# The same instructions in another order of calls on all five engines

## The diff under test

The calls are the same, with one wait more (on `xn2_lo_ready`, in `last_hidden_chunk`); their order differs on all engines. In the front and the tail many calls move by one or a few places. The slot function is cut at another point of the cycle, and its inner order is new. In the tail `last_hidden_chunk` moves ahead of `hidden(23, 1)`, and the calls of `silu` move. The core of the diff:

```diff
 TensorE, last_hidden_chunk
+                pe.wait_ge(sig("xn2_lo_ready"), 2 * ITEMS)
                 pe.wait_ge(sig("attn_done"), ITEMS)
 TensorE, slot(s); after: each line from apply_expert on only while s < 23
-                attention(s - 2)
-                output(s - 4, 4)
-                output(s - 4, 5)
-                output(s - 4, 6)
-                output(s - 4, 7)
-                if group_of(s) is not None:
-                    apply_expert(group_of(s))
-                hidden(s - 3, 0)
-                hidden(s - 3, 1)
-                keys(s - 1)
-                queries(s - 1)
-                hidden(s - 3, 2)
-                hidden(s - 3, 3)
-                keys_by_token(s - 1)
-                output(s - 3, 0)
-                output(s - 3, 1)
-                key_sums(s - 1)
-                output(s - 3, 2)
-                context(s - 1)
-                hidden(s - 3, 4)
-                hidden(s - 3, 5)
-                mixing(s - 1)
-                output(s - 3, 3)
-                queries_by_feature(s - 1)
-                hidden(s - 3, 6)
-                hidden(s - 3, 7)
+                hidden(s - 3, 5)
+                output(s - 3, 2)
+                output(s - 3, 3)
+                context(s - 1)
+                hidden(s - 3, 6)
+                queries_by_feature(s - 1)
+                mixing(s - 1)
+                hidden(s - 3, 7)
+                    apply_expert(group_of(s + 1))
+                    attention(s - 1)
+                    output(s - 3, 4)
+                    output(s - 3, 5)
+                    hidden(s - 2, 0)
+                    hidden(s - 2, 1)
+                    output(s - 3, 6)
+                    output(s - 3, 7)
+                    hidden(s - 2, 2)
+                    keys(s)
+                    hidden(s - 2, 3)
+                    queries(s)
+                    hidden(s - 2, 4)
+                    keys_by_token(s)
+                    output(s - 2, 0)
+                    output(s - 2, 1)
+                    key_sums(s)
...
 TensorE, tail
             hidden(23, 0)
+            output(22, 6)
+            last_hidden_chunk()
             hidden(23, 1)
-            output(22, 6)
...
             last_output_chunks(0)
-            last_hidden_chunk()
...
 ScalarE, slot(s)
-                slope(s - 4, 6)
+                if s > 10:
+                    queries_by_feature(s - 2)
+                hidden_input(s - 3)
                 slope(s - 4, 7)
-                hidden_input(s - 3)
+                slope(s - 3, 0)
                 if s > 4:
                     attention_input(s - 1)
-                slope(s - 3, 0)
                 slope(s - 3, 1)
...
 GpSimd, slot(s)
+                if s > 10:
+                    low_part(s - 4, 1)
+                if s > 10:
+                    deviations2(s - 3)
+                if s > 10:
+                    move_rows(s - 1, 2)
+                if s > 10:
+                    deviations1(s - 1)
                 move_rows(s, 0)
                 move_rows(s, 1)
+                if s > 10:
+                    scale_queries(s - 2)
+                if s > 10:
+                    move_rows(s - 1, 3)
...
                 low_part(s - 3, 0)
-                low_part(s - 3, 1)
-                deviations2(s - 2)
-                move_rows(s, 2)
-                move_rows(s, 3)
-                deviations1(s)
-                scale_queries(s - 1)
```

More of the change, by code:

```diff
@@ L702, in _ @@
             normalised_tiles(3, 0)
+            hidden(0, 0)
             context(2)
-            hidden(0, 0)
+            hidden(0, 1)
+            mixing(2)
             normalised_tiles(3, 1)
-            mixing(2)
-            hidden(0, 1)
+            hidden(0, 2)
+            hidden(0, 3)
             logits(3)
             queries_by_feature(2)
+            output(0, 0)
+            hidden(0, 4)
+            attention(2)
             value_bias(3)
-            hidden(0, 2)
-            output(0, 0)
@@ L713, in _ @@
-            hidden(0, 3)
+            output(0, 1)
             ranks()
-            attention(2)
-            hidden(0, 4)
+            keys(3)
             hidden(0, 5)
-            keys(3)
-            output(0, 1)
+            output_bias(3)
             output(0, 2)
             output(0, 3)
-            output_bias(3)
             hidden(0, 6)
+            queries(3)
+            output(0, 4)
             hidden(0, 7)
-            output(0, 4)
             output(0, 5)
+            hidden(1, 0)
@@ L727, in _ @@
+            hidden(1, 1)
             output(0, 6)
             output(0, 7)
-            queries(3)
+            hidden(1, 2)
             keys_by_token(3)
[L731 to L735, removed]
             output(1, 0)
             output(1, 1)
+            hidden(1, 3)
+            key_sums(3)
+            hidden(1, 4)
             output(1, 2)
-            hidden(1, 4)
-            hidden(1, 5)
+            queries_by_feature(3)
@@ L741, in _ @@
             context(3)
             output(1, 3)
+            hidden(1, 5)
             mixing(3)
-            queries_by_feature(3)
             hidden(1, 6)
+            value_bias(4)
+            attention(3)
             hidden(1, 7)
-            attention(3)
             output(1, 4)
             output(1, 5)
+            hidden(2, 0)
+            hidden(2, 1)
             output(1, 6)
             output(1, 7)
-            hidden(2, 0)
-            hidden(2, 1)
+            hidden(2, 2)
             keys(4)
-            value_bias(4)
@@ L756, in _ @@
             queries(4)
-            hidden(2, 2)
+            output(2, 0)
             hidden(2, 3)
-            output(2, 0)
+            keys_by_token(4)
             output(2, 1)
+            output_bias(4)
             output(2, 2)
+            key_sums(4)
             hidden(2, 4)
+            output(2, 3)
+            context(4)
             hidden(2, 5)
-            output(2, 3)
-            keys_by_token(4)
-            output_bias(4)
+            queries_by_feature(4)
             hidden(2, 6)
+            mixing(4)
@@ L768, in _ @@
             hidden(2, 7)
-            key_sums(4)
+            attention(4)
             output(2, 4)
             output(2, 5)
-            context(4)
-            queries_by_feature(4)
+            output(2, 6)
+            output(2, 7)
+            value_bias(5)
             hidden(3, 0)
             hidden(3, 1)
-            mixing(4)
-            output(2, 6)
-            output(2, 7)
+            queries(5)
             hidden(3, 2)
-            value_bias(5)
-            attention(4)
+            keys(5)
@@ L782, in _ @@
+            output(3, 0)
             hidden(3, 3)
             output_bias(5)
-            output(3, 0)
             hidden(3, 4)
-            keys(5)
-            queries(5)
             output(3, 1)
@@ L799, in _ @@
             attention(5)
-            queries(6)
-            keys(6)
             output(3, 4)
             output(3, 5)
+            hidden(4, 0)
             output(3, 6)
+            hidden(4, 1)
             output(3, 7)
+            keys(6)
+            output(4, 0)
+            queries(6)
             keys_by_token(6)
-            hidden(4, 0)
-            hidden(4, 1)
-            key_sums(6)
             hidden(4, 2)
             hidden(4, 3)
+            output(4, 1)
+            key_sums(6)
+            hidden(4, 4)
+            output(4, 2)
+            hidden(4, 5)
             context(6)
[L813 to L816, removed]
+            output(4, 3)
+            queries_by_feature(6)
+            hidden(4, 6)
+            output(4, 4)
             mixing(6)
-            output(4, 2)
-            output(4, 3)
-            hidden(4, 6)
             hidden(4, 7)
-            queries_by_feature(6)
-            output(4, 4)
             output(4, 5)
@@ L829, in _ @@
             hidden(5, 1)
+            keys(7)
+            queries(7)
             hidden(5, 2)
-            keys(7)
             hidden(5, 3)
-            queries(7)
+            keys_by_token(7)
             output(5, 0)
-            keys_by_token(7)
-            hidden(5, 4)
             output(5, 1)
             key_sums(7)
+            output(5, 2)
+            hidden(5, 4)
             hidden(5, 5)
+            context(7)
+            output(5, 3)
+            queries_by_feature(7)
             hidden(5, 6)
[L841 to L844, removed]
             mixing(7)
+            output(5, 4)
+            attention(7)
+            output(5, 5)
             hidden(5, 7)
-            attention(7)
+            keys(8)
             queries(8)
-            keys(8)
-            output(5, 4)
-            output(5, 5)
             output(5, 6)
@@ L890, in slot @@
+            output(6, 4)
+            output(6, 5)
+            hidden(7, 0)
+            hidden(7, 1)
+            output(6, 6)
+            output(6, 7)
+            hidden(7, 2)
+            keys(9)
+            hidden(7, 3)
+            queries(9)
+            hidden(7, 4)
+            keys_by_token(9)
```

(227 more changed lines are left out.)

373 lines of the change are left out of this document (180 added, 193 removed).

## What the kernel has to compute

```python
for i in range(DEPTH):                        # 6 layers
    xn = layernorm(x, ln1_w[i], ln1_b[i])
    q, k, v = heads(xn @ wq[i]), heads(xn @ wk[i]), heads(xn @ wv[i])
    q = softmax(q, axis=-1)                   # over the 16 features of a head
    k = softmax(k, axis=-2)                   # over the tokens
    context = einsum('bhnd,bhne->bhde', k, v)
    x = einsum('bhnd,bhde->bhne', q, context) @ wo[i] + bo[i] + x
    xn = layernorm(x, ln2_w[i], ln2_b[i])
    x = leaky_relu(xn @ w1[i]) @ w2[i] + x    # 128 -> 512 -> 128
# beside it, on the normalised input:
g = silu(y_of_best_expert * its_probability)
return x_in + s * g                           # s: what the six layers give
```

## Where the time went without the edit

| | |
|---|---|
| time, median of 3 runs | 591.29 us (590.0 to 592.04) |
| span of the execution in the profile | 588.1 us |
| TensorE busy, matmuls | 574.6 us (98%) |
| TensorE busy, weight loads | 512.2 us (87%) |
| VectorE busy | 488.7 us (83%) |
| ScalarE busy | 434.7 us (74%) |
| GpSimd busy | 326.8 us (56%) |
| TensorE busy from 0 to 10 us and from 10 to 20 us | 7.98 and 8.24 us |
| TensorE busy from 580 us to the end (8.10 us) | 4.63 us |
| granted TensorE clock | 1.000 |

### Profiler output for the unedited kernel

The page is one execution under the profiler, slowest core; times in us unless marked ns, Lnnn a source line. Parts: engine busy times, 40 slices in busy tenths (PEclk is TensorE's granted clock), DMA queues, the critical chain, the costliest instruction groups (busy, mean ns, idle before and its releaser), DMA issues.

```text
span 588.1 us, 12233 instructions
## 1 busy us (share of the span) xinstructions
PE 574.6 (98%) x4157; PEld 512.2 (87%) x4157; DVE 488.7 (83%) x831; ACT 434.7 (74%) x764; POOL 326.8 (56%) x396
## 2 busy tenths in 40 slices
PE   7999999999999999999999999999999999999997
PEld 7899888888978989889889898898898898888887
DVE  4887898979878888889889888888898788788675
ACT  2679595875876877868868768768778687687762
POOL 6897145656853863441451542433524767877663
PEclk9999999999999999999999999999999999999999
DMA  8409242323323344445444435445452442432202
GB/s 268 120 12 327 75 161 82 128 91 124 130 86 118 104 130 144 120 132 164 124 136 156 128 127 164 110 154 151 113 164 68 120 148 83 126 130 62 79 37 108
DMA packets 75374, 73.57 MB, mean 125 GB/s; under 512 B 27312, under 2 KB 65584, under 8 KB 75312
## 3 DMA queue, kind: packets, MB, share of 16 engines
q1 hardware_dynamic: 72688, 68.51, 37.1%
q0 software_dynamic: 2048, 4.20, 2.4%
q10 hardware_dynamic: 576, 0.09, 0.1%
HBM read 40.26 MB, written 32.51 MB: 124 GB/s over the span
## 4 chain that ended last, share of the span: by engine, by line
PE 75%; POOL 8%; issue 5%; DVE 4%; DMA 3%; ACT 3%; SPq 1%; another core or an unknown queue 0%; ACTq 0%; DVEq 0%; POOLq 0%
PE psY L538 24%; PE psH L432 6%; PE psT L580 6%; PE psH L433 6%; PE psH L434 6%; PE psS L612 6%; PE psM L592 6%; PE psT L427 5%; PE psT L646 5%; PE psS L481 2%; POOL gate L2130 1%; POOL qsm L2176 1%; DMA turned<-through 1%; POOL gate L2111 1%; POOL rstd L2079 1%
## 5 line engine op out<-in xcount | busy, mean ns | idle before, releaser
L538 PE MATMUL psY<-w_all,hid 128*128 128x128 f32 x1504 | 183.4, 275 | 1.5 <-DVE hid L1599 0.8
L538 PEld LDWEIGHTS psY<-w_all,hid 128*128 128x128 f32 x1504 | 177.0, 192 | 4.9 <-issue 2.3
L1599 DVE TENSOR_TENSOR hid<-psH,hsl 128x512 f32<-128x512 f32 x191 | 126.9, 678 | 17.5 <-ACT hsl L990 16.3
L990 ACT ACTIVATE hsl<-psH 128x512 f32<-128x512 f32 x191 | 108.1, 591 | 36.4 <-PE psH L434 32.7
L2176 POOL TENSOR_TENSOR qsm<-qe,qrec 128x1024 f32<-128x1024 f32 x24 | 46.5, 1938 | 107.9 <-DVE qrec L1675 107.9
L2154 POOL TENSOR_TENSOR xn_lo<-xn,xn_hi 128x512 fp32r<-128x512 f32 x48 | 60.7, 1285 | 66.7 <-ACT xn_hi L1062 65.2
L432 PE MATMUL psH<-xn_hi,w_hi 128*128 128x512 f32 x191 | 85.7, 449 | 1.0 <-DVE hid L1599 1.0
L1028 ACT ACTIVATE xh<-X,shift,rstd 128x128 f32<-128x128 f32 x188 | 77.0, 483 | 7.5 <-POOL shift L2083 7.2
L433 PE MATMUL psH<-xn_hi,w_lo 128*128 128x512 f32 x191 | 75.6, 396 | 0.0
L434 PE MATMUL psH<-xn_lo,w_hi 128*128 128x512 f32 x191 | 75.3, 394 | 0.0
L2079 POOL TENSOR_TENSOR rstd<-veps,minus_half 128x8 f32<-128x8 f32 x44 | 73.3, 1666 | 0.0
(11 more groups left out here) (163 smaller groups left out, 997.5 us busy)
## 6 DMA issues: line engine op xcount, KB each, us to landing
through<-turn SPq DMA_DIRECT2D x22, 512.0 KB
turn<-through SPq DMA_DIRECT2D x88, 128.0 KB
through<-blocks SPq DMA_DIRECT2D x20, 512.0 KB
turned<-through SPq DMA_DIRECT2D x80, 128.0 KB
wb<-expert_rows SPq DMA_DIRECT2D x40, 128.0 KB, 2.0
sorted_x<-blocks SPq DMA_DIRECT2D x5, 512.0 KB, 5.5
xs_xsT<-sorted_x SPq DMA_DIRECT2D x40, 64.0 KB, 2.4
sorted_y<-ys SPq DMA_DIRECT2D x10, 256.0 KB, 2.4
```

The lines of the kernel that those rows point to most:

```text
L538: last = nc.tensor.matmul(tile(psY, t), tile(hid[:, c, :], t), w2_all[:, n // NBATCH, c, :], start=(c == 0 and t == 0), stop=(c == NC - 1) ...
L990: nc.scalar.activation(hsl[:, i % 2, :], psH[:, i % 2, :], ACT.Copy, scale=SLOPE) \
L1599: nc.vector.tensor_tensor(hid[:, i % NC, :], psH[:, i % 2, :], hsl[:, i % 2, :], ALU.max) \
```

## Measured

New time over old: 1.0044, so close to no change.

The changed kernel takes 592.4 us (median of 17 runs, 592.07 to 596.69) against 590.56 us (17 runs, 589.51 to 592.69) before. The two medians stand at 1.0031; over all executions the ratio is 1.0044, 95% interval 1.0026 to 1.0062. It is a little slower.

The account below looks back on a forecast made before the run. The prediction took TensorE to bound the kernel, busy in 574.6 of 588.1 us. From 591.3 us it took off 3.5 us won back and added 1 us of new waits: 588.8 us, range 584.5 to 593.5 us.

Parts of the forecast that it names:

- There a new order has nothing to take out; it can only open a stall: In the steady slots, where TensorE never waits (40.00 of 40.00 us busy), reordering the same instructions gains nothing and may add waits.
- the sum of their matmuls: The nine slots between attention products at 229.86 and 436.43 us take 22.95 us each, said to equal their matmuls' total.
- 3 to 4 us back in front: Of some 6 us TensorE idle between the ends, mostly before 240 us, plus short hidden waits, 3 to 4 us return.
- 0.2 to 0.4 us in each of some four slots: Slots without an expert group: attention waits for a 1.03 us copy behind about 0.9 us of products, losing about 1 us.
- The ends barely change: TensorE's idle 3.8 us in the first 20 us and about 3.5 us in the last 8 us stay nearly the same.
- The strongest way to end slower: Shorter distance from queries to their transposes: TensorE waits 0.3 us in each of 14 slots, 4 us, no front gain: 595 us.

## Afterwards

### Why the prediction failed

The prediction said 588.8 us, faster; measured were 592.4 us, slower. The time lies inside the range of 584.5 to 593.5 us, the direction is wrong.

**Main cause of the measured outcome.** The new order inside the repeated slot made ten slots 0.33 us longer each (the time from one attention product to the next, 23.28 us instead of 22.95 us), 3.25 us in all at full clock. A loop over four engines now holds this period: attention on TensorE, sum and statistics on VectorE, deviations on GpSimd, the second norm and then the key exponential on ScalarE, and back to TensorE's transposed keys. Leaving two of the eight activations of that norm out, with TensorE's work and all orders unchanged, brought the period to 23.00 us and executions at full clock from 592.3 to 588.9 us; 2.7 us of this lie in the ten slots. That is the number that shows it. About 0.05 us of each slot's 0.33 us stayed.

**"There a new order has nothing to take out; it can only open a stall"**: right, and the most important sentence. The step that failed is the next one, the charge for that stall: the four slots or so without an expert group were charged with 1 us and those with one, the ten steady ones, with nothing, without a reason. The ten cost 3.25 us. The orders of calls showed it. On ScalarE the key exponential moved from behind six activations of the norm to behind eight and a slope, 0.8 us and 0.5 us of work, where TensorE's transposes had about 0.5 us of slack (exponential done at 264.7 us, transposes at 265.24 us). The norm starts 0.59 us sooner, so the exponential comes 0.5 us later, and TensorE's turn comes 0.23 us sooner: the slack is gone. Of the distances between calls, the prediction compared only the one on TensorE from the queries to attention. That those slots equal "the sum of their matmuls" was not shown by the rows that it named, but the row of 40.00 us busy out of 40.00 us supports it.

**"3 to 4 us back in front"**: the term that was mis-sized next to it. At full clock the new front, with one pair of calls on VectorE swapped back, reaches the attention of item 8 only 0.44 us earlier (206.28 us against 206.72 us); for the changed kernel itself the estimate is about 0.9 us. So some 3 us of the expected gain did not come. In the profile of the changed kernel TensorE's idle time moved rather than shrank: from 80 to 100 us it fell from 0.89 to 0.11 us, from 120 to 140 us it rose from 1.07 to 1.20 us.

**"0.2 to 0.4 us in each of some four slots" for the copy of the transposed queries**: right as a wait. TensorE waits for that copy 0.28 us in a slot without an expert group, as the changed kernel's waits show (us in total, times, longest):

```profile
PE psT L649 <- ACT qsmT L1125: 1.1, 4, 0.3
PE psY L567 <- DVE hid L1638: 1.1, 1, 1.1
```

Yet the last five periods, from item 18 to item 23, became 0.48 us shorter together, so the 1 us was no net loss.

**"The ends barely change"**: the tail costs 0.47 us. The last products wait 1.1 us for VectorE's leaky chunk (the second line above), a wait that wasn't there before.

**The strongest way to end slower** named the distance from queries to their transposes, 0.3 us in each of 14 slots. The size per slot was near (0.33 us, in ten slots), the place wrong: the wait that showed was that of the keys. When the key exponential was moved ahead again, together with the query maxima, a wait of 0.22 us for the scaled queries appeared in its place and the period did not shorten (23.27 us at best). So the named way was, as far as that run shows, the next one in line.

**The clock** was in no step. In the changed kernel's profile TensorE waits 2.0 us for the first item's mix from 28.6 us on, as VectorE first makes half a norm. The granted clock falls within that wait (mean 0.70 from 29 to 30 us), is 0.50 from 31 to 34 us and 1.00 again from 37 us, and six of 17 executions take 594.8 us and more. With the mix ahead of that half norm seven of seven stayed at 0.999 or 1.000. The clock is not what made the kernel slower: the kernel before has executions below 1.000 as well, 12 of the 23 whose clock is on record, and at full clock the difference is 592.3 against 589.8 us, 2.5 us, where the means over all executions differ by 2.7 us. The Trainium skill (TensorE: Matmul & The Clock Gate, "What's actually happening") states that the clock has two levels only, 1.2 and 2.4 GHz, and this trace agrees: whole stretches show 0.50 or 1.00, and values between them stand only where a stretch holds a change.

### What to carry to other kernels

In a pipelined loop whose bottleneck engine is full, a new order has nothing to gain and can lose. Before changing it, measure the period between two equal calls, then walk once round every chain that leaves the bottleneck engine and comes back, and note its slack; here it was about 0.5 us, and two more activations of 0.4 us and a slope of 0.5 us ahead of one exponential, with TensorE's turn 0.23 us sooner, used it up though the norm ahead of it started 0.59 us sooner. When such a loop holds the period, mending one wait can show another of the same length: with the wait of 0.23 us for the keys mended the period stayed, and a wait of 0.22 us for the queries stood in its place. A busy share of 99.6% doesn't show any of it.

### What the runs showed of the hardware

A hidden wait of 0.23 us in a slot leaves no idle time in the records: the stretch from 240 to 280 us lists 39.85 us busy out of 40.00 us, while the slot and three quarters in it lost 0.6 us, by an estimate from 0.33 us a slot. Spacing of starts is the safer reading.

More alternations between 512-column and 128-column products cost nearly nothing. A hidden chunk behind 128-column products holds the issue for 0.32 us in its first product instead of 0.23 us, but eight 128-column products ahead of such a chunk take 0.81 us from start to start instead of 0.89 us, so the two nearly cancel. With seven runs of hidden chunks in a slot instead of four the period was 23.00 us against 22.95 us, once the loop was shorter.

In the changed kernel's profile the clock fell to 1.2 GHz within one wait of 2.0 us early in the kernel and came back some 7 us later; the run with the shortened norm shows the same with a wait of 1.5 us. Of the executions with this front, 12 of 27 are below full clock; with a wait of 1.03 us near the same place none of seven is. The kernel before also has executions below it (eleven at 0.997 with 590.8 to 592.3 us and one at 0.994 with 594.0 us, against 589.1 to 590.6 us at 1.000); where its clock falls was not traced.
